# Attention's mask term: from VectorE in halves of a row to GpSimd in pieces of 1024 columns

### Which function is being tuned?

```python
def layer1(h, inlayer2, adj_mat, W1, w2, b2, w3, b3):
    in_fts = jnp.einsum('ne,he->nh', inlayer2, W1)
    f1 = in_fts @ w2 + b2
    f2 = in_fts @ w3 + b3
    logits = adj_mat * (f1[:, None] + f2[None, :])
    bias_mat = -1e9 * (1.0 - (adj_mat > 0))
    coefs = softmax(leaky_relu(logits, 0.01) + bias_mat, axis=1)
    return coefs @ h

h = maximum(layernorm(x), 0); x = x + layer0(h, adj)
h = maximum(layernorm(x), 0); x = x + layer1(h, ...)      # the change acts here
h = maximum(layernorm(x), 0); x = x + layer2(h, adj)
h = maximum(layernorm(x), 0); x = x + layer3(h, adj)
```

### What was edited?

R becomes two buffers of 1024 columns. GpSimd writes the mask term into them in four pieces for each tile, straight from adj's row buffer, up to two pieces ahead. VectorE keeps its two multiplications by halves, waits for each, and then adds and takes the maximum in four pieces. The load of adj for tile t+2 now waits for the last of tile t's maxima. GpSimd's layer-norm roots of that stage are put between the pieces.

```diff
--- before.py
+++ after.py
@@ -211,7 +211,7 @@
         early.close()
         early = ExitStack()
         ET = early.enter_context(nc.sbuf_tensor("ET", [P, BUFS, R4, P], F32))
-        R = early.enter_context(nc.sbuf_tensor("R", [P, HALF], F32))
+        R = early.enter_context(nc.sbuf_tensor("R", [P, 2, QCOLS], F32))
         early.close()
         hi = sb("hi", [P, BUFS, ROWS], F32R)
         lo = sb("lo", [P, BUFS, ROWS], F32R)
@@ -284,6 +284,7 @@
         bent = sem("bent")
         biased = sem("biased")
         masked = sem("masked")
+        weighted = sem("weighted")
         m_ready = sem("m_ready")
         exp_done = sem("exp_done")
         et_turned = sem("et_turned")
@@ -460,13 +461,13 @@
                 sp.dma_start(ring[:, e, :], adj_d[e * P:(e + 1) * P, :]).then_inc(adj_in[e], 16)
             for u in range(1, TILES // 2):
                 for e in range(2):
-                    sp.wait_ge(biased, u * 4 + (2 * e - 2))
+                    sp.wait_ge(masked, QUARTERS * (2 * u + e - 1))
                     sp.dma_start(ring[:, e, :], adj_d[bass.ds(u * (2 * P) + e * P, P), :]).then_inc(adj_in[e], 16)
 
 
             def after_layer1(c):
                 if c < 2:
-                    sp.wait_ge(biased, 2 * (TILES - 2 + c + 1))
+                    sp.wait_ge(masked, QUARTERS * (TILES - 1 + c))
                 else:
                     sp.wait_ge(et_turned, ESTEPS - GROUPS * (4 - c))
 
@@ -1264,22 +1265,22 @@
                     n = t * 2 + (c + 1)
                     half_of = slice(c * HALF, (c + 1) * HALF)
                     dve.wait_ge(bent, n)
-                    dve.tensor_tensor(lg[:, half_of], lg[:, half_of], a[:, half_of], ALU.mult)
+                    dve.tensor_tensor(lg[:, half_of], lg[:, half_of], a[:, half_of], ALU.mult).then_inc(weighted, 1)
                     beside(c * 3)
-                    if isinstance(n, int) and n == 1:
-                        dve.wait_ge(spent, STEPS)
-                    else:
-                        dve.wait_ge(masked, n - 1)
-                    dve.tensor_scalar(R[:, :], a[:, half_of], 0.0, MASKED, ALU.is_le, ALU.mult).then_inc(biased, 1)
-                    beside(c * 3 + 1)
-                    settle(dve_carry, biased, n)
-
-                    dve.tensor_tensor_reduce(lg[:, half_of], lg[:, half_of], R[:, :], 1.0,
-                                             -3e38 if c == 0 else mx[:, 0:1], ALU.add, ALU.max, mx[:, c:c + 1])\
-                       .then_inc(masked, 1)
-                    if c == 0:
-                        beside(2)
-                dve.wait_ge(masked, t * 2 + 2)
+                    dve.wait_ge(weighted, n)
+                    for h in range(2):
+                        q = 2 * c + h
+                        k = t * QUARTERS + q
+                        if k:
+                            dve.wait_ge(masked, k)
+                        dve.wait_ge(biased, k + 1)
+
+                        dve.tensor_tensor_reduce(lg[:, q * QCOLS:(q + 1) * QCOLS], lg[:, q * QCOLS:(q + 1) * QCOLS],
+                                                 R[:, h, :], 1.0, -3e38 if q == 0 else mx[:, 1 - h:2 - h],
+                                                 ALU.add, ALU.max, mx[:, h:h + 1]).then_inc(masked, 1)
+                        if q < QUARTERS - 1:
+                            beside(c * 3 + 1 + h)
+                dve.wait_ge(masked, t * QUARTERS + QUARTERS)
                 dve.tensor_scalar(negm[:, i % 4:i % 4 + 1], mx[:, 1:2], -1.0, None, ALU.mult).then_inc(m_ready, 1)
                 beside(5)
 
@@ -1368,9 +1369,29 @@
             pool.wait_ge(d_ready, 2)
 
 
-            for prep in (1, 2):
-                for s in range(0, BLOCKS):
-                    root(prep, s)
+            for s in range(0, BLOCKS):
+                root(1, s)
+
+            def mask_part(t, q):
+
+                k = t * QUARTERS + q
+                if q == 0:
+                    pool.wait_ge(adj_in[t % 2], 16 * (ROWTILE_USES + t // 2 + 1))
+                if k == 0:
+                    pool.wait_ge(spent, STEPS)
+                if k > 1:
+                    pool.wait_ge(masked, k - 1)
+                pool.tensor_scalar(R[:, q % 2, :], ring[:, t % 2, q * QCOLS:(q + 1) * QCOLS], 0.0, MASKED,
+                                   ALU.is_le, ALU.mult).then_inc(biased, 1)
+
+            for t in range(TILES):
+                mask_part(t, 0)
+                mask_part(t, 1)
+                if t % R4 == 3 and t > R4:
+                    root(2, t // R4 - 1)
+                mask_part(t, 2)
+                mask_part(t, 3)
+            root(2, BLOCKS - 1)
 
             class Chain:
 
```

### Where does the old version spend its time?

One profiled execution on the slowest core, in us unless ns is written; L12 is line 12 of the kernel. 1 busy time (PEld: TensorE's weight loads), 2 busy tenths in 40 slices (PEclk: granted clock), 3 DMA queues, 4 the chain that ended last, 5 costly groups with the idle time before them and its releaser, 6 DMA issues.

```text
span 1472.6 us, 22624 instructions
## 1 busy us (share of the span) xinstructions
PE 1283.5 (87%) x8198; PEld 1090.2 (74%) x8198; DVE 1167.8 (79%) x1993; ACT 1063.2 (72%) x1932; POOL 398.2 (27%) x887
## 2 busy tenths in 40 slices
PE   5377998999947998998899899999999989999990
PEld 3256776888847988888888888777788767777780
DVE  3879996688779999999999567777777766777772
ACT  3457777677758998998899557766666766777662
POOL 0011002000000101101110103666555542665546
PEclk9779998999977999999999999999999999999995
DMA  9999875889964444444444536555656455567620
GB/s 326 395 383 371 347 276 204 313 314 354 351 266 172 172 172 145 151 171 165 172 172 172 228 124 257 234 225 223 259 224 229 172 229 229 229 246 300 236 62 14
DMA packets 80719, 341.84 MB, mean 232 GB/s; under 512 B 3680, under 2 KB 13024, under 8 KB 73440
## 3 DMA queue, kind: packets, MB, share of 16 engines
q1 hardware_dynamic: 67216, 315.11, 56.4%
q10 hardware_dynamic: 13392, 25.30, 4.5%
HBM read 313.13 MB, written 27.26 MB: 231 GB/s over the span
## 4 chain that ended last, share of the span: by engine, by line
PE 36%; DVE 32%; POOL 17%; DMA 6%; issue 4%; SPq 3%; ACT 2%; POOLq 0%; ACTq 0%
POOL ps L1390 8%; PE TP L623 6%; PE TP L535 6%; DVE ring L1277 5%; DVE ring L1267 5%; DVE R L1273 4%; DMA ring<-in_adj_dram 4%; PE OT L557 4%; PE OT L559 4%; PE OT L558 4%; PE OT L646 3%; PE OT L647 3%; PE OT L648 3%; DVE e_beside L1277 3%; DVE e_beside L1267 2%
## 5 line engine op out<-in xcount | busy, mean ns | idle before, releaser
L684 PE MATMUL OT<-H,ET 128*128 128x128 f32 x2048 | 284.8, 283 | 41.0 <-ACT ET L943 39.7
L684 PEld LDWEIGHTS OT<-H,ET 128*128 128x128 f32 x2048 | 250.8, 193 | 65.8 <-ACT ET L943 62.0
L832 ACT ACTIVATE hi<-TP 128x512 fp32r<-128x512 f32 x256 | 152.4, 597 | 126.8 <-PE TP L535 126.1
L1115 DVE TENSOR_TENSOR lo<-TP,hi 128x512 fp32r<-128x512 f32 x256 | 175.1, 687 | 67.5 <-ACT hi L832 65.8
L1068 DVE TENSOR_TENSOR lo<-TP,hi 128x512 fp32r<-128x512 f32 x256 | 172.7, 687 | 66.9 <-ACT hi L762 64.2
L762 ACT ACTIVATE hi<-TP 128x512 fp32r<-128x512 f32 x256 | 151.7, 597 | 95.2 <-PE TP L623 84.9
L535 PE MATMUL TP<-idf,ring 128*128 128x128 f32 x1280 | 191.8, 272 | 0.0
L535 PEld LDWEIGHTS TP<-idf,ring 128*128 128x128 f32 x1280 | 159.5, 140 | 41.9 <-issue 0.2
L623 PE MATMUL TP<-idf,ring 128*128 128x128 f32 x1024 | 159.5, 280 | 21.1 <-DMA ring<-in_adj_dram 21.0
L623 PEld LDWEIGHTS TP<-idf,ring 128*128 128x128 f32 x1024 | 132.4, 145 | 59.6 <-DMA ring<-in_adj_dram 16.6
L943 ACT ACTIVATE ET<-TP 128x512 f32<-128x512 f32 x256 | 143.2, 629 | 12.5 <-PE TP L669 12.4
(11 more groups left out here) (197 smaller groups left out, 3016.5 us busy)
## 6 DMA issues: line engine op xcount, KB each, us to landing
ring<-in_adj_dram SPq DMA_DIRECT2D x120, 2048.0 KB, 8.9
ring<-at_scratch SPq DMA_DIRECT2D x24, 2048.0 KB, 7.9
at_scratch<-ring ACTq DMA_DIRECT2D x24, 1024.0 KB, 10.8
ring<-in_adj_dram SPq DMA_DIRECT2D x4, 1024.0 KB, 7.6
H<-in_L_gnn_inlayer_dram SPq DMA_DIRECT2D x2, 1024.0 KB, 8.2
e_beside<-in_L_gnn_inlayer_dram SPq DMA_DIRECT2D x2, 1024.0 KB, 13.4
out_dram<-X SPq DMA_DIRECT2D x8, 256.0 KB, 7.0
W<-in_L_gnn_W_dram ACTq DMA_DIRECT2D x1, 128.0 KB, 4.1
```

Of the source, the lines that this page charges most:

```text
L684: mm = pe.matmul(OT[i // R4][:, r * P:(r + 1) * P], ET[:, g % BUFS, k, :], H[:, g * R4 + k, :], start=(g == 0 and k == 0), stop=(g == GROU ...
L832: act.activation(HI[n % DEEP].rearrange("p (r m) -> p r m", r=R4), src, ACT.Copy)\
L1115: dve.tensor_tensor(LO[n % DEEP].rearrange("p (r m) -> p r m", r=R4), src, HI[n % DEEP].bitcast(F32).rearrange("p (r m) -> p r m", r=R4), ...
```

### How long did it take before?

| | before |
|---|---|
| three runs, median | 1473.35 us |
| the profiled execution, its time and its span | 1474.38 us, 1472.6 us |
| busy over the span: TensorE, VectorE, ScalarE, GpSimd | 87%, 79%, 72%, 27% |
| attention's mask term on VectorE (L1273), first and last start | 427.2 and 827.6 us |
| 425 to 833 us (408 us): TensorE, VectorE, ScalarE, GpSimd busy | 354.40, 402.78, 362.29, 42.26 us |
| 700 to 750 us (50 us): TensorE, VectorE, ScalarE, GpSimd busy | 45.01, 49.47, 45.59, 5.57 us |
| granted clock of TensorE at 700 to 750 us | 1.00 |
| starts of GpSimd's L1348, which comes once in four tiles | 664.78, 716.10, 767.40 us |
| load of one adj transfer, issue to landing (median) | 8.9 us |

### What did the forecast say?

VectorE was taken to bound attention at 12.83 us a tile. VectorE's 9.2, GpSimd's 4.4, layer norm's 0.4 and 0.6 us for hand-overs and starts made 14.6 us, 57 us more over 32 tiles: 1530 us, range 1485 to 1595.

### Did it help?

New time over old: 1.0871, so slower.

| | before | after |
|---|---|---|
| median of the runs | 1474.45 us (4 runs) | 1603.34 us (4 runs, 1602.18 to 1603.43) |
| ratio to before, 95% interval | | 1.0871, 1.0856 to 1.0886 |
| span of the profiled execution | 1472.6 us | 1601.6 us |
| first and last start of a mask-term instruction | 427.2 and 827.6 us | 427.6 and 953.6 us |
| one tile, by those starts | 400.4 / 63 x 2 = 12.71 us | 526.0 / 127 x 4 = 16.57 us |

The loss is in attention: 32 x (16.57 - 12.71) = 124 us of the 129 us. What follows the last mask-term start takes 645.0 us before (1472.6 - 827.6) and 648.0 us after.

What follows compares the result with a forecast made beforehand.

Steps and rivals of the forecast that it cites:

- the term for a piece: Attention, GpSimd's mask term of 1024 columns: perhaps 1.1 us with two operations, four pieces 4.4 us a tile.
- the bad case: Attention: if a GpSimd piece costs nearer 1.7 us, the time goes towards 1600 us.
- The extrapolation: GpSimd piece: from 0.20 us for 4 columns and 0.29 us for 128, 1024 columns take about 0.95 us.
- The exclusion between the engines: Attention: GpSimd reading the row buffer and VectorE's multiply or maximum with both inputs in SBUF don't overlap; each holds up the other.
- The sum in turns: Attention tile: VectorE's 9.2 us plus GpSimd's 4.4 us make 13.6 us; with small terms 14.6 us, about 1530 us.
- The other side: Attention: exclusion holds up only GpSimd, which fits into slack; ScalarE sets 11.8 us a tile, about 1440 us; chance of faster 0.15.
- The small terms: Attention tile: 0.6 us for hand-overs and extra starts; the later release of the row buffers should hide behind the longer tile.

### Why was the prediction wrong?

Two lines of the kernel before bear on it, one from the groups of GpSimd and one from the timeline:

```profile
L1363 POOL TENSOR_SCALAR deg<-deg 128x32 f32<-128x32 f32 x1 | 0.3, 310 | 0.0
...
664.62 2.29 DVE L1267 TENSOR_TENSOR e_over<-e_over,ring 128x2048 f32<-128x2048 f32 x1
```

- **The main cause: GpSimd's mask piece is slow in itself.** GpSimd's instruction with comparison and multiply over 1024 columns takes 3.63 us with VectorE idle, four pieces 14.5 us a tile, more than the whole tile before (12.71 us). After the change GpSimd was busy for 149.77 of 150 us in the middle of attention and the tile took 16.57 us. With VectorE's multiplications left out, so that hardly any piece waited, the kernel still took 1543.92 us, 69 us over before.
- **The step that failed is the term for a piece.** The prediction took 0.95 us from a copy of 128 columns and a tiny multiply, raised it to "perhaps 1.1 us" for the two operations, and named 1.7 us as the bad case. The extrapolation holds for a copy (1.04 us at 1024 columns), not for this instruction, which measured 3.63 us. The trace of the kernel before had a sign of it: one addition of 32 columns on GpSimd (L1363) took 0.310 us, more than the copy of 128 columns with 0.292 us. So the forecast of 1530 us (1485 to 1595) had the direction right, but the range ended 8 us below the measured 1603.34 us.
- **The exclusion between the engines: right that it exists, wrong in how it enters the sum.** The prediction read it from two short GpSimd instructions that took 2.27 and 3.30 us beside VectorE, and added both engines' times in turns. The one of 2.27 us ended with the VectorE instruction; the one of 3.30 us (664.78 to 668.08 us) ended 1.2 us behind the multiply, which ended at 666.91 us, so it was held at its start and did its own work afterwards. The mask pieces behave in the same way: each that started during a multiply took 3.49 us and what was left of the multiply, and in a kernel of its own, beside a stream of multiplies, a piece took 5.16 us. But VectorE is held only for the beginning of the piece, 0.66 to 0.72 us a maximum in attention and 0.84 us a multiply in the stream, and for the rest of the 3.63 us both work: 54 of 64 multiplies of attention ran beside the later part of a piece and took 2.28 or 2.29 us, as before. The Trainium skill ("SBUF — State Buffer", section "Who interferes with whom") states that a VectorE instruction with two SBUF inputs contends with a GpSimd instruction that reads SBUF. By that rule the traces agree: 5.16 us for a piece beside multiplies, 3.63 us alone. The Trainium skill ("SBUF — State Buffer", section "Summary: rules for kernel authors") has the second of the two blocked until the first finishes. For VectorE behind a GpSimd piece the measurement differs, 0.84 us of 3.63 us, and it decides.
- **What the exclusion cost:** with the multiplications left out the kernel took 1543.92 us, 1603.34 - 1543.92 = 59 us less than the change. GpSimd was the bound, so it was the waiting of its pieces for the multiplies that counted, not VectorE's.
- **The sum in turns is too high at any price of a piece:** VectorE's two-input work of 9.2 us a tile and four pieces of 3.63 us would have made over 23 us a tile in place of 16.57 us. With the pieces computed by a multiply and an add, 1.05 us each, the kernel took 1501.14 us and not 1530. With the comparison alone, 2.77 us, it took 1533.71 us, where the prediction expected about 1600 us already at 1.7 us. The two errors, a piece too cheap and an overlap too small, partly cancelled; that the forecast came as near as 73 us is in part luck.
- **The other side, a saving down to 1440 us, was not reached.** Even with the piece of 1.05 us the hold-ups made VectorE's instructions 2.5 us a tile longer (2.1 us in the maxima and multiplies, 0.4 us in the rest), as much as it had given away (2.44 us), and the split came on top. With GpSimd computing only half of the columns, the mask term of the others left out, the kernel took 1468.36 us.
- **The small terms held.** The four maxima, the small buffers and the later release of the row buffers, with the mask term back on VectorE, took 1487.59 us, 12 us over before, that is 0.4 us a tile at most, since the mask term was split as well there.

### What carries over to other kernels?

Price an instruction that moves to GpSimd with that very operation and size: here a copy, a multiply-add and a comparison with multiply of the same 1024 columns took 1.04, 1.05 and 3.63 us. Then multiply by the count and set it against the whole period of the loop, before any gain on the relieved engine is counted. And count hold-ups in both directions where VectorE reads two operands from SBUF: even GpSimd work that fits in its own time with room to spare can cost VectorE as much as it took away.

### What did the runs show of the hardware that was not expected?

- On GpSimd one addition or one comparison of 1024 columns takes 2.77 us, a multiply followed by an add 1.05 us, which is what a copy takes (1.04 us). Comparison and multiply take 3.63 us. Fewer operations are not cheaper there; why the forms differ was not tried.
- The Trainium skill ("GPSIMD Engine Reference", section "3.1 Elementwise — side-by-side cycle accounting") gives about 2.6 cycles an element for an addition of two tensors, and about 4.5 us for 2048 columns of it. No run here shows that form.
- GpSimd holds a multiply of VectorE up for 0.84 us of a 1024-column piece, close to the 0.83 ns a column of a copy ((1.040 - 0.615) us / 512) times 1024. That this is the time of its reading, with the computing behind it, is an inference from these numbers. Pieces of 512 columns fit it: the maxima behind them took 1.51 us in place of the 1.94 us behind 1024 columns, and 0.43 us for 512 columns is again 0.83 ns a column. The pieces of a multiply and an add fit it too: a maximum behind one took 1.94 us, as behind the comparison with multiply.
- Two engines that wait for each other can both stay below full: with the comparison alone VectorE and GpSimd were each busy for about 139.6 of 150 us, and the kernel was 60 us slower than before.
